# One counter for eight transfers, k ahead of q, and V stored ahead of the second norm, in a six-layer linear-attention kernel

### Which function is being tuned?

```python
def _favor_phi(x, omega):
    x = x * D_HEAD ** (-0.25)
    u = jnp.einsum('bhsd,dm->bhsm', x, omega)
    nrm = 0.5 * jnp.sum(x * x, axis=-1, keepdims=True)
    phi = jnp.concatenate([jnp.exp(u - nrm), jnp.exp(-u - nrm)], axis=-1)
    return phi * M_FEAT ** (-0.5)
...
q = proj(Wq[l], bq[l])
k = proj(Wk[l], bk[l])
v = proj(Wv[l], bv[l])
Qp = _favor_phi(q, omega[l])
Kp = _favor_phi(k, omega[l])
a = _causal_linear_attention(Qp, Kp, v)
...
a = jnp.einsum('bsd,de->bse', a, Wo[l]) + bo[l]
h1 = _layer_norm(out + a, g1[l], be1[l])
y = jax.nn.relu(jnp.einsum('bsd,df->bsf', h1, W1[l]) + bf1[l])
y = jnp.einsum('bsf,fd->bsd', y, W2[l]) + bf2[l]
out = _layer_norm(h1 + y, g2[l], be2[l])
```

### What does the change do?

The eight transfers of a unit go on one semaphore, `paired`, and each waits for the one before to have landed. Of the two projections k's comes first in a step and q's later; in the logits and features k's rows stand first, at rows 0 and 1 of `pairs`. The readers wait for four transfers (k) and for all eight (q). On VectorE `store_values` stands ahead of the second norm's `normalise` instead of behind it. `FIRST_DUE`, which sets where some products are cut into pieces, goes from 92 to 88.

```diff
-FIRST_DUE = 92
+FIRST_DUE = 88
...
-V_BQ, V_BK, V_G1, V_BE1, V_G2, V_BE2, V_BF1 = 0, 1, 2, 3, 4, 5, 6
+V_BK, V_BQ, V_G1, V_BE1, V_G2, V_BE2, V_BF1 = 0, 1, 2, 3, 4, 5, 6
...
-        freed = {"wo": ("t1_ready", 1, 1), "q": ("operands_ready", 4, 2), "k": ("operands_ready", 4, 4), "kv": ("state_added", 0, 0),
+        freed = {"wo": ("t1_ready", 1, 1), "k": ("operands_ready", 4, 2), "q": ("operands_ready", 4, 4), "kv": ("state_added", 0, 0),
...
-            for what, u in (("wo", g.b), ("ff", g.c), ("q", g.p), ("z2", g.d), ("eT", g.quant(4)), ("kt0", g.f), ("kt1", g.f),
-                            ("z1", g.b), ("v", g.f), ("k", g.p), ("h0", g.b), ("h1", g.b), ("kv", g.f), ("h2", g.b), ("h3", g.b),
+            for what, u in (("wo", g.b), ("ff", g.c), ("k", g.p), ("z2", g.d), ("eT", g.quant(4)), ("kt0", g.f), ("kt1", g.f),
+                            ("z1", g.b), ("v", g.f), ("q", g.p), ("h0", g.b), ("h1", g.b), ("kv", g.f), ("h2", g.b), ("h3", g.b),
...
                             for i in range(NG):
                                 row = 32 * (2 * j + i) + 16 * term
+
+                                if j + term + i > 0:
+                                    ck.wait("paired", g.p, 128, 64 * j + 32 * term + 16 * i)
                                 sp.dma_start(pairs[row:row + 16, :, :], src[HC * i:HC * (i + 1), j, :])\
-                                    .then_inc(s[f"paired{2 * j + i}"], 16)
+                                    .then_inc(s["paired"], 16)
...
-                wide(bank("qk"[j], f), weights(f, (W_Q, W_K)[j]), x_dim[:, f % NB, :], pieces).then_inc(s["projected"], 1)
+                wide(bank("kq"[j], f), weights(f, (W_K, W_Q)[j]), x_dim[:, f % NB, :], pieces).then_inc(s["projected"], 1)
...
-                for row in (2, 3, 0, 1):
+                for row in range(4):
                     rows4 = slice(32 * row, 32 * row + 32)
-                    ck.wait(f"paired{row}", f, 32, 32)
+                    if row % 2 == 0:
+                        ck.wait("paired", f, 128, 32 * row + 64)
...
-                for i in range(NG):
-                    ck.wait(f"paired{2 * j + i}", f - 1, 32, 32)
-                act.activation(qk[:, j, :], bank_of["qk"[j], f][:, :], ACT.Identity, bias=vec[:, l, V_BQ + j:V_BQ + j + 1])\
+                ck.wait("paired", f - 1, 128, 64 * j + 64)
+                act.activation(qk[:, j, :], bank_of["kq"[j], f][:, :], ACT.Identity, bias=vec[:, l, V_BK + j:V_BK + j + 1])\
...
-                row = (2, 3, 0, 1)[i]
-                dst = qf[:, f % 2, row, :] if row < 2 else kf[:, row - 2, :]
+                dst = kf[:, i, :] if i < NG else qf[:, f % 2, i - NG, :]
                 ck.wait("logits_ready", f, 4, i + 1)
                 ck.wait("attended", f - 2, 2, 2)
-                act.activation(dst, X[:, row, :], ACT.Exp).then_inc(s["features_ready"], 1)
+                act.activation(dst, X[:, i, :], ACT.Exp).then_inc(s["features_ready"], 1)
...
                 if g.a is not None:
                     divide(g.a, 0)
+                if g.f is not None:
+                    store_values(g.f)
                 if g.c is not None:
                     ck.wait("rstd2", g.c, 1, 1)
                     if g.c <= U - NB:
                         ck.wait("z2_transposed", g.c - 1, 1, 1)
                     ck.wait("x_scaled", g.c - 1, 1, 1)
                     normalise(z2, t2, 2, "z2_ready")
-                if g.f is not None:
-                    store_values(g.f)
                 if g.a is not None:
                     divide(g.a, 1)
```

More of the change, by code:

```diff
@@ L134, in build @@
             x_loaded0 x_loaded1 stats0 mv0 vep0 rstd0 z0_ready z0_transposed x0_dim x0_tok
-            projected operands_ready paired0 paired1 paired2 paired3 logits_ready features_ready q_masked v_projected v_stored
+            projected operands_ready paired logits_ready features_ready q_masked v_projected v_stored
             k_transposed ktok_stored scores_ready pw_ready kv_ready state_added state_ready
@@ L537, in operands @@
                 ck.wait("projected", f, 2, j + 1)
-                for i in range(NG):
-                    ck.wait(f"paired{2 * j + i}", f - 1, 32, 32)
-                act.activation(qk[:, j, :], bank_of["qk"[j], f][:, :], ACT.Identity, bias=vec[:, l, V_BQ + j:V_BQ + j + 1])\
+                ck.wait("paired", f - 1, 128, 64 * j + 64)
+                act.activation(qk[:, j, :], bank_of["kq"[j], f][:, :], ACT.Identity, bias=vec[:, l, V_BK + j:V_BK + j + 1])\
                     .then_inc(s["operands_ready"], 1)
-                act.activation(sq[:, j, :], bank_of["qk"[j], f][:, :], ACT.Square, bias=b_sq[:, l, j:j + 1], scale=SQ_SCALE)\
+                act.activation(sq[:, j, :], bank_of["kq"[j], f][:, :], ACT.Square, bias=b_sq[:, l, j:j + 1], scale=SQ_SCALE)\
                     .then_inc(s["operands_ready"], 1)
             def features(f, i):
-                row = (2, 3, 0, 1)[i]
-                dst = qf[:, f % 2, row, :] if row < 2 else kf[:, row - 2, :]
+                dst = kf[:, i, :] if i < NG else qf[:, f % 2, i - NG, :]
                 ck.wait("logits_ready", f, 4, i + 1)
                 ck.wait("attended", f - 2, 2, 2)
-                act.activation(dst, X[:, row, :], ACT.Exp).then_inc(s["features_ready"], 1)
+                act.activation(dst, X[:, i, :], ACT.Exp).then_inc(s["features_ready"], 1)
             def mask_queries(f, g):
@@ L623, in _ @@
             dve.wait_ge(s["const_loaded"], 112)
-            v.tensor_scalar(b_sq[:, :, :], vec[:, :, V_BQ:V_BQ + 2], SQ_SCALE, None, ALU.mult).then_inc(s["bsq_ready"], 1)
+            v.tensor_scalar(b_sq[:, :, :], vec[:, :, V_BK:V_BK + 2], SQ_SCALE, None, ALU.mult).then_inc(s["bsq_ready"], 1)
             for l in range(L):
@@ L930 @@
     arrays["in_vectors"] = np.ascontiguousarray(np.concatenate(
-        [given[n][:, :, None] for n in ["bq", "bk", "g1", "be1", "g2", "be2"]]
+        [given[n][:, :, None] for n in ["bk", "bq", "g1", "be1", "g2", "be2"]]
         + [given["bf1"].reshape(L, FB, P).transpose(0, 2, 1), np.tile(given["omega"], (1, H, 1))], axis=2))
```

### What does the profiler show before the change?

How to read it: one execution, slowest core, us unless ns; L and a number is a source line. 1 busy time by engine, 2 the same in 40 slices (tenths; PEclk the granted TensorE clock), 3 DMA queues, 4 the chain that set the end, 5 groups by cost and what they waited for, 6 DMA issues and landing times.

```text
span 2680.9 us, 135357 instructions
## 1 busy us (share of the span) xinstructions
PE 2230.4 (83%) x60710; PEld 1763.6 (66%) x60710; DVE 1679.8 (63%) x5549; ACT 1201.3 (45%) x2033; POOL 921.8 (34%) x1025
## 2 busy tenths in 40 slices
PE   4787788888888888888888888888888888888887
PEld 3665566666666666666666666766666767677766
DVE  3665566666666666666666575666666666565655
ACT  3344444444444544444444444444544454444442
POOL 3354534333333333333332323232424232323233
PEclk8998989999999999999999999999999999999999
DMA  6322321232222232222222222222313132324240
GB/s 111 52 49 49 56 42 39 46 66 42 50 42 51 43 68 42 51 42 50 42 51 61 51 42 51 40 53 53 58 35 58 34 58 39 70 54 74 53 71 26
DMA packets 114256, 138.32 MB, mean 52 GB/s; under 512 B 15248, under 2 KB 62992, under 8 KB 113680
## 3 DMA queue, kind: packets, MB, share of 16 engines
q1 hardware_dynamic: 113680, 129.67, 26.4%
HBM read 20.56 MB, written 8.39 MB: 11 GB/s over the span
## 4 chain that ended last, share of the span: by engine, by line
DVE 38%; PE 32%; issue 16%; POOL 13%; DMA 1%; ACT 0%; SPq 0%; POOLq 0%; DVEq 0%; ACTq 0%
DVE pw L655 13%; PE G L326 13%; DVE z L647 6%; PE B L421 6%; DVE st L679 4%; PE X L381 4%; DVE vbd L718 4%; POOL h L844 4%; POOL h L847 4%; POOL rstd L818 4%; DVE stats L639 3%; PE B L413 3%; DVE t L702 2%; DVE cum L672 2%; PE G L396 2%
## 5 line engine op out<-in xcount | busy, mean ns | idle before, releaser
L655 DVE TENSOR_TENSOR pw<-X,cst 128x512 f32<-128x512 f32 x768 | 473.9, 680 | 182.2 <-PE X L381 182.2
L326 PE MATMUL G<-h_dim,w 128*128 128x256 f32 (+1 forms) x1358 | 476.6, 492 | 120.3 <-DVE vbd L718 118.5
L567 ACT ACTIVATE relu<-G,vec 128x512 f32<-128x512 f32 x384 | 264.5, 692 | 602.5 <-PE G L326 602.0
L816 POOL TENSOR_TENSOR vep<-mv,cst 128x4 f32<-128x4 f32 x224 | 45.7, 204 | 1267.6 <-DVE mv L643 1267.4
L540 ACT ACTIVATE qk<-G,vec 128x512 f32<-128x512 f32 x192 | 132.3, 689 | 733.1 <-PE G L326 728.2
L326 PEld LDWEIGHTS G<-h_dim,w 128*128 128x128 f32 x1358 | 291.1, 228 | 258.0 <-DVE vbd L718 159.5
L421 PE MATMUL B<-vbd,pw 128*32 128x18 f32 x24576 | 289.3, 188 | 201.3 <-issue 201.2
L421 PEld LDWEIGHTS B<-vbd,pw 128*32 128x32 f32 x24576 | 267.2, 112 | 213.6 <-issue 209.8
L460 PE MATMUL G<-w,relu 128*128 128x128 f32 x3072 | 383.7, 278 | 0.8 <-ACT relu L567 0.8
L687 DVE TENSOR_SCALAR rden<-B 128x32 f32<-128x32 f32 x192 | 34.2, 178 | 541.4 <-PE B L421 541.4
L460 PEld LDWEIGHTS G<-w,relu 128*128 128x128 f32 x3072 | 357.8, 192 | 17.1 <-issue 16.1
(11 more groups left out here) (69 smaller groups left out, 3279.0 us busy)
## 6 DMA issues: line engine op xcount, KB each, us to landing
pairs<-qk SPq DMA_DIRECT2D x384, 128.0 KB, 4.5
pairs<-sq SPq DMA_DIRECT2D x384, 128.0 KB, 4.9
xin<-in_x SPq DMA_DIRECT2D x16, 256.0 KB, 4.9
xe<-in_x SPq DMA_DIRECT2D x16, 256.0 KB, 4.3
result<-res SPq DMA_DIRECT2D x16, 256.0 KB, 3.8
xin<-result SPq DMA_DIRECT2D x16, 256.0 KB, 5.1
result<-x_tok SPq DMA_DIRECT2D x16, 256.0 KB, 5.0
w<-in_W SPq DMA_DIRECT2D x12, 256.0 KB, 5.3
```

The costliest lines, as they stand in the source:

```text
L326: last = mm(to[:, k * n:(k + 1) * n], coef, src[:, k * n:(k + 1) * n], start=True, stop=True)
L567: act.activation(relu[:, k, :], bank_of[("h0", "h1", "h2", "h3")[k], b][:, :], ACT.Relu, bias=vec[:, b // NB, V_BF1 + k:V_BF1 + k + 1]).th ...
L655: v.tensor_tensor(pw[:, m, row, :].rearrange("p (a t) -> p a t", a=8), X[:, row, :].rearrange("p (a t) -> p a t", a=8), cst[:, C_CAUSAL:C_ ...
```

### How long did it take before?

| | before |
|---|---|
| time, median of 3 | 2679.54 us (2678.47 to 2681.97) |
| profiled execution: time, span | 2682.68 us, 2680.9 us |
| TensorE busy | 2230.4 us, 83% |
| VectorE busy | 1679.8 us, 63% |
| ScalarE busy | 1201.3 us, 45% |
| GpSimd busy | 921.8 us, 34% |
| chain that ended last | VectorE 38%, TensorE 32%, issue 16%, GpSimd 13%, DMA 1% |
| hardware_dynamic DMA queue | 113680 packets, 129.67 MB, 26.4% of 16 engines |

### What happened to the run time?

The edit cost 1.1% of the run time.

The changed kernel took 2710.79 us (median of 4, 2705.9 to 2713.82) against 2680.03 us beside it: a ratio of 1.0113, 95% interval 1.0095 to 1.013. It is slower by 31 us, 1.1%, where the prediction had 190 us more than before and a lower bound of 2720 us.

The account below looks back on a forecast made before the run. The prediction took TensorE and VectorE releasing each other as the bound before, then a closed loop of eight transfers and q's logits, 29.2 us against 27.2 us: 95 times 2.0 us is 190 us, so about 2870 us, range 2720 to 3150.

Parts of the forecast that it names:

- What bounds the kernel before: Kernel before: transfers have over 10 us to spare; TensorE and VectorE releasing each other set the step of 27.2 us.
- The loop becomes the bound: Eight transfers in a row plus the logits of q take 29.2 us, longer than the 27.2 us step, so they bound it.
- The size of the loop: Per step: eight landings at an estimated 3.5 us with queue wake-up, 28 us, plus 1.2 us for q's logits: 29.2 us.
- the turn: From the start of q's logits to the next chain's first issue: about 1.2 us of the 1.4 us read for all logits.
- No gain counted for V: Storing V before the second norm frees the hidden products' bank, 118.5 us, but TensorE would wait longer for transfers: none counted.
- k first adds nothing to the loop: Projecting k first starts the chain early; q's operands are ready before k's four transfers land, so it adds nothing.
- The way to the other side: A lone transfer costs only 3.2 us: 26.8 us for eight and q's logits, end near 2640 us; chance of faster 0.08.

### Why was the prediction wrong?

**The main cause, shown.** The change holds a large gain and a larger loss. With the store of V moved alone, the kernel took 2448 us instead of 2680; with the whole change but without the waits between transfers, 2447 us; with the waits, 2711 us. So making each of the eight transfers of a unit wait for the one before costs 263 us, and the kernel ends 31 us slower because that closed loop lasts 27.5 us a step, just above the 27.2 us that a step took before. In the changed kernel 77% of the chain that ended last are landings of these transfers; before it was 1% DMA.

**What bounds the kernel before: right.** The prediction held that the transfers had over 10 us to spare and that TensorE and VectorE released each other. DMA was 1% of the chain that ended last, VectorE 38% and TensorE 32%. GpSimd's part, 13%, the rstd that the second norm waits for, was left out and belonged in it: it stood ahead of the store of V that TensorE waited for.

**The loop becomes the bound: right.** The prediction closed it through eight landings and the logits of q, and the chain after shows exactly these pieces.

**The size of the loop: wrong, and this is the step that failed.** The prediction put a lone landing, with the wake-up of the queue, at an estimated 3.5 us, eight of them at 28 us, and the turn at 1.2 us for the logits of q: 29.2 us. In two turns read from the chain after, of 28.05 and 26.87 us, the eight landings took 25.5 us on average, twelve of the sixteen 3.02 to 3.11 us, the wake-ups 0.3 us and the logits of q 1.6 us: 27.5 us, which is what the 95 steps took on average. So the landings with their wake-ups were set 2.2 us too long, the main part of the miss, and the turn 0.4 us too short. Because the loop competes with a step of 27.2 us, an error of 1.7 us in 29 left 0.3 us of the forecast 2.0 us per step, and 95 such errors are 160 us, the whole miss. The fastest landing in the trace before, 3.2 us, was the better number, since even that one had a neighbour issued 0.6 us behind it; all 768 landings after averaged 3.19 us.

**The turn was set too short, for a reason that the trace shows.** TensorE idles while it waits for the last landing, and then often computes the logits at the lower clock: in 38 of the 96 units the sixteen products took over 1.6 us. Windows of the kernel after (us, busy us of PE, PEld, DVE, ACT, POOL, granted clock, DMA share, GB/s):

```profile
1314.00:1315.10 1.10, 1.08 (x20) 0.24 (x24) 0.94 (x8) 0.00 (x0) 1.02 (x2) 1.00 0.00 0
1342.00:1344.20 2.20, 2.13 (x17) 0.47 (x18) 0.00 (x0) 0.13 (x1) 1.18 (x3) 0.50 0.00 0
1338.00:1342.00 4.00, 0.55 (x16) 0.00 (x0) 3.17 (x15) 2.04 (x4) 2.52 (x3) 0.79 0.10 33
```

The row that the prediction read shows 1.14 us for all 32 products and nothing for q's half, so its 1.2 us rested on no row; at the higher clock it held. At a granted clock of 1.00 the sixteen logits of q took 1.20 us of the chain; at 0.50 (1.2 GHz), after 4 us in which TensorE was busy for 0.55 us, they took 2.07 us. The Trainium skill, page "TensorE: Matmul & The Clock Gate", section "What's actually happening", says that the array's clock is halved by a gate when it has been idle; these rows agree.

**No gain counted for V: right, with the wrong price beside it.** The prediction held that TensorE would only wait longer for the transfers. Putting V back behind the norm in the changed kernel gave 2722 us, only 11 us more. But the gain hidden there is 230 us, not the 118.5 us of the one wait that the prediction read: without the stall a gap by "issue" was shorter too (201.2 us before, 140.9 us with only V moved), and the hidden products ran at the lower clock less often (476.6 us of busy time before, 379.2 us then). The loss from the loop is then measured against a step of 24.8 us (the mean of the 95 steps with free transfers), not 27.2 us, which is why removing the waits pays 263 us and not 31.

**k first adds nothing to the loop: right as far as it is shown.** The prediction held that q's operands are ready before k's four transfers have landed. In the kernel after, q's first transfer was issued 0.07 us behind k's last landing on average, so the queue did not wait for them. With free transfers the kernel took 2447.4 us with k first and 2448.4 us with q first. No run put q first while the transfers waited for each other.

**The way to the other side** was a lone landing of 3.2 us and an end near 2640 us. The landings did average 3.19 us, yet the kernel was slower, since the wake-ups (0.3 us a turn) and the logits at the lower clock (0.3 us a turn on average) made the loop 27.4 us and not 26.8 us. That 3.2 us came out is in part luck: most landings took about 3.05 us, and 99 of the 768 took over 3.3 us, together 84 us more than at 3.05 us each. Without these the loop would be an estimated 26.5 us (27.4 us less 84 us over 96 units), under the old step.

### What carries over to other kernels?

When a change puts asynchronous work in a row, write down the closed loop, count its pieces, and compare it with the step: just around equality a tenth of its length decides the sign, so take the shortest duration seen for a piece that will run alone (here 3.2 us, where the estimate was 3.5 us and the measured mean 3.19 us) and leave the range open to both sides. When a change has two parts, price each against the other's absence: here a gain of 230 us and a loop worth 263 us looked like a loss of 1%. A wait removed on the engine that leads can be worth twice its row (here 230 us for a row of 118.5 us), because gaps and a lowered clock behind it can go with it.

### What did the runs show of the hardware?

A lone transfer of 128 KB within on-chip memory took 3.04 us from issue to landing (median 3.1 us over all 768), but its packets moved for a small part of that. The DMA view of the kernel after over one transfer issued at 1347.21 us, in 40 slices of 0.076 us:

```profile
DMA  0000000000000000549974430000000000000000
GB/s 0 0 0 0 0 0 0 0 0 0 0 0 0 0 0 27 215 188 295 322 215 161 161 134 0 0 0 0 0 0 0 0 0 0 0 0 0 0 0 0
```

Bytes move in 9 of the 40 slices, about 0.7 us; some 1.1 us pass before the first packet and 1.2 us between the last and the landing. Eight in a row pay these 2.3 us each time, while four issued about 0.6 us apart share them: in the kernel before, four of them took 6.8 us (median) from the first issue to the last landing, where four in a row need 12.2 us.

The Trainium skill, page "DMA: Bandwidth & Descriptors", section "Anatomy of one DMA — SWDGE (gpsimd) path", fits a fixed cost of about 2.0 us plus the bytes over 436 GB/s and gives most of the fixed part to the completion. That fit is for transfers issued from GpSimd. By it 128 KB would take an estimated 2.3 us, so eight in a row would have been an estimated 18 us, under a step of 24.8 or 27.2 us, and no bound at all; these transfers from the sync engine's queue measured 3.04 us, with as much of the fixed part ahead of the first packet as behind the last one.

Some landings of a row were longer: the first transfer of a turn took 4.26 us at 1315.24 us and 3.04 us at 1344.15 us, with the same 64 rows to move. What the trace shows in the long one is a packet of the queue that the page calls instruction, which moved 480 packets of 16 KB in this run. Two lines of the DMA view from 1315.2 to 1319.5 us, the first in slices of 0.11 us:

```profile
DMA  0000000000034955900000000000101010000000
q8 instruction: 1, 0.02, 2.0%
```

The packet of 16 KB began 1.69 us after the issue and took 1.36 us. The transfer's last four packets, the lone digits on the right, began only as it ended. In the transfer at 1344.15 us such a packet came 2.53 us after the issue, when all data had moved. Of the 768 landings of the kernel after, 99 took over 3.3 us; each had an instruction packet under way, and in 90 of them late data packets began within 0.06 us of its end. The 96 landings with none took at most 3.2 us. That the packet holds the transfer up is read from these times; no run took it away.

The gap by "issue" ahead of the attention products has such a packet too. In the six traces there are 542 of these gaps over 0.6 us, and in 538 an instruction packet had ended 1.2 to 2.0 us before TensorE went on. That packet took 1.62 us on average in the kernel before and 1.13 us with only V moved, 1.57 us with two transfers in flight and 1.09 us with all eight free, and the gap is longer where the packet is. This suggests that TensorE waits there for its next instructions, and that transfers lengthen their arrival; no run tries it.
